# Both heads' value products side by side, the turned maxima and the turned output of an older pair behind them

## The chip, the cores and the metric

The kernel runs on one Trainium2 chip as the same program on its 8 cores, each with its own share of the tokens; the cores don't exchange data. The metric is the device time in microseconds (us) of the slowest core, a median over runs. Engines are named as in the profile: PE is TensorE (matmuls), PEld its weight loads, DVE is VectorE, ACT ScalarE, POOL GpSimd, SP SyncE. PSUM is the memory of 8 banks into which PE writes.

## What is computed

A block of attention and a small MLP, then a feed-forward block, each wrapped in a layer norm and added to its input. The change lies in the attention, whose reference is, per batch of 512 tokens with 16 heads of 64:

```python
q = (_ln(x, lnq_s, lnq_b) @ Wq + bq).reshape(Bq, Sq, H, HD).transpose(0, 2, 1, 3)
k = (_ln(x, lnk_s, lnk_b) @ Wk + bk).reshape(Bq, Sq, H, HD).transpose(0, 2, 1, 3)
v = (_ln(x, lnv_s, lnv_b) @ Wv + bv).reshape(Bq, Sq, H, HD).transpose(0, 2, 1, 3)
scores = jnp.einsum('bhqd,bhkd->bhqk', q, k) / SMAX
p = jax.nn.softmax(scores + mask, axis=-1)
att = jnp.einsum('bhqk,bhkd->bhqd', p, v).transpose(0, 2, 1, 3).reshape(Bq, Sq, AHD)
h = att @ Wo + bo + x
```

Each core does 256 queries against all 512 keys of its batch.

## The kernel before

Each engine has its own instruction list, written out by hand, and the engines meet only at semaphores: a wait holds everything behind it on its engine. Operands are split into a high and a low part (`kh`/`kl`, `qh`/`ql`, `phi`/`plo`, `wqh`/`wql`), so most products are three matmuls.

The 16 heads go in 8 pairs, j = 0 to 7 (`LAST` is 7). A pair passes through these operations, with the profile's line numbers:

- `keys(j)`, `queries(j)` on PE (L235, 3 matmuls each, bank KQ, and bank PV for the queries of pairs 0 and 1); ACT rounds the high parts (L614, L618), DVE makes the low ones (`keys_lo` L808, `queries_lo` L813).
- `scores(j, t)` on PE for the query tile t = 0, 1 (L300, both heads, banks SC and SC+1, for t = 0 also the mask L303); DVE takes the maximum of each row (`maxima`, L824, into `neg`), and after t = 1 a small copy (`maxima_again`, L820).
- `turn_maxima(j)` on PE (L312, 2 matmuls): the maxima are transposed into bank SC. DVE adds a base and writes `shift` (`shift_rows`, L831, releases `shift_made`).
- `shifted(j, g)` on PE: the scores again, transposed, with the shift added (L326 the shift, L340 the products, g = 0, 1 a half of the keys); ACT takes the exponential (`exp`, L626, into `p32`) and rounds it to `phi` (L634); POOL takes the rest as `plo` (L744). For pair 6, g = 1 and pair 7, g = 1 DVE does that (`last_lo`, L863), and for pair 7, g = 0 DVE makes `phi` (L911).
- `values(j, h)` on PE for the head h = 0, 1: 24 matmuls each, 8 times the lines L362, L363, L364, into bank PV. For pair 7 it is `last_values(half)` (L381 to L383).
- `normalise(j)` on DVE (L836, L840, releases `norm_made`), `turn_att(j)` on PE (L392, 2 transposes into bank SC+1), `attention_out(j)` on DVE (L846, into the tile that the profile calls `wqk`, releases `att_made`).

The loop over steps i = 0 to 6 interleaves the pairs: `keys(i+2)`, `scores(i+1, 0)`, `shifted(i, 0)`, `scores(i+1, 1)`, `shifted(i, 1)`, `queries(i+2)`, then the value products of pair i-1 with `turn_maxima(i+1)` and `turn_att(i-2)` between its heads. Keys and queries end with step 5. After the loop come `shifted(7, 0)`, `shifted(7, 1)`, `values(6, 0)`, `turn_att(5)`, `values(6, 1)`, the first projections, `last_values`, and so on.

The waits that matter: `scores(j, 0)` writes banks SC and SC+1, so it waits for `shift_made` of the pair before and, from j = 4, for `att_made` of pair j-4, whose turned output stood in SC+1:

```python
            pe.wait_ge(s["shift_made"], j)
        if j >= 4:
            pe.wait_ge(s["att_made"], j - 3)
```

`shifts(7)`, the start of `shifted(7, 0)`, waits for `shift_made` of pair 7 and then for both exponentials of pair 6. `scores(j, 1)` waits for the first maxima. On DVE each step's list is `maxima(i+1, 0)`, `keys_lo(i+2)`, `maxima(i+1, 1)`, `maxima_again`, `low_halves` (L859, a check of weights), `queries_lo(i+2)`, `shift_rows(i+1)`, `attention_out(i-2)`, `normalise(i-1)`.

Of the kernel before, what the change touches and what calls it, by code (L numbers as in the profile page):

```python
# [90 lines left out]
def build(nc, a, out):  # L91
    with ExitStack() as stack:
# [90 lines left out]
        def tile(t):  # L183
            return slice(t * P, (t + 1) * P)
# [8 lines left out]
        def pv_at(j):  # L193

            return ps[:, PV if j < LAST else SC, 0:PV_END].rearrange("p (h t w) -> p h t w", h=2, w=V1)
# [4 lines left out]
        def is_pair(j):  # L200
            return 0 <= j < PAIRS
# [12 lines left out]
        with nc.Block() as block:  # L214
# [17 lines left out]
            def _(pe):  # L232
# [5 lines left out]
                def keys(j):  # L238
                    if j == 0:
                        pe.wait_ge(s["wk_in"], 16)  # L240
                        pe.wait_ge(s["zk_made"], 1)
                        pe.matmul(ps[:, KQ, :], wk[:, tile(0)], zk[:], start=True, stop=True).then_inc(s["k_out"], 1)
                        return
                    pe.wait_ge(s["wkl_made"], 1)
                    pe.wait_ge(s["zkl_made"], 1)
                    pe.wait_ge(s["kl_made"], j)
                    pe.wait_ge(s["ql_made"], j)
                    w = tile(j)
                    split_product(ps[:, KQ, :], ((wkh[:, w], zkh[:]), (wkl[:, w], zkh[:]), (wkh[:, w], zkl[:])))\
                        .then_inc(s["k_out"], 1)  # L250

                def queries(j):
                    if j == 0:
                        pe.wait_ge(s["wq_in"], 16)
                        pe.wait_ge(s["zq_made"], 1)
                        pe.matmul(queries_at(0), wq[:, tile(0)], zq[:], start=True, stop=True).then_inc(s["q_out"], 1)
                        return
                    pe.wait_ge(s["wql_made"], 1)
                    pe.wait_ge(s["zql_made"], 1)
                    pe.wait_ge(s["ql_made"], j)  # L260
                    if j >= 2:
                        pe.wait_ge(s["kl_made"], j + 1)
                    w = tile(j)
                    split_product(queries_at(j), ((wqh[:, w], zqh[:]), (wql[:, w], zqh[:]), (wqh[:, w], zql[:])))\
                        .then_inc(s["q_out"], 1)

                def value_tile(n):

                    if n == LAST_TILE:
                        pe.wait_ge(s["ql_made"], 2)  # L270

                    if n == 0:
                        pe.wait_ge(s["zv_made"], 1)
                        pe.wait_ge(s["wv_in"], 16)
                    if n == 1:
                        pe.wait_ge(s["v_scales_set"], 1)
                    if n == 2:
                        pe.wait_ge(s["v_hi"], 1)
                    if 3 <= n < LAST_TILE:
                        pe.wait_ge(s["v_lo"], n - 2)  # L280
                    pe.matmul(ps[:, value_bank(n), :], zv[:, tile(n // 2)], wv[:, n % 2 * 512:n % 2 * 512 + 512],  # L281
                              start=True, stop=True).then_inc(s["v_out"], 1)

                def scores(j, t):

                    u = j % SLOTS
                    if t == 0:
                        pe.wait_ge(s["kh_made"], j + 1)
                        pe.wait_ge(s["qh_made"], j + 1)
                        if j == 0:  # L290
                            pe.wait_ge(s["constants_set"], 1)
                            pe.wait_ge(s["v_scales_set"], 1)
                        else:
# [3 lines that stand above are left out]
                    else:  # L297
                        pe.wait_ge(s["max_made"], 2 * j + 1)
                    for h in A_B:
                        ins = pe.matmul(ps[:, SC + h, :], qh[u][HALF[h], tile(t)], kh[u][HALF[h], :], start=True, stop=t > 0)  # L300
                    if t == 0:
                        for h in A_B:
                            ins = pe.matmul(ps[:, SC + h, S - 2:S], mask_row[HALF[h], 0:P], mask_row[HALF[h], P:P + 2],  # L303
                                            start=False, stop=True)
                    ins.then_inc(s["sc_out"], 1)

                def turn_maxima(j):
                    pe.wait_ge(s["max_twice"], j + 1)
                    if j == 0:
                        pe.wait_ge(s["ident_set"], 1)  # L310
                    for t in range(QT):
                        ins = pe.matmul(ps[:, SC, tile(t)], neg[j % 2][:, t, :], ident_r[:], start=True, stop=True)  # L312
                    ins.then_inc(s["max_turned"], 1)
# [15 lines left out]
                def shifted(j, g):  # L329

                    u = j % SLOTS
                    if g == 0:
                        pe.wait_ge(s["kl_made"], j + 1)
                        pe.wait_ge(s["ql_made"], j + 1)
                        shifts(j)
                    for t in range(2):
                        at = tile(2 * g + t)
                        for n, (w, m) in enumerate(((kh[u], qh[u]), (kl[u], qh[u]), (kh[u], ql[u]))):
                            for h in A_B:
                                ins = pe.matmul(ps[:, ST + 2 * g + h, t * OWN_TOKENS:(t + 1) * OWN_TOKENS],  # L340
                                                w[HALF[h], at], m[HALF[h], :], start=False, stop=(t, n) == (1, 2))
                    ins.then_inc(s["st_out"], 1)

                def values(j, h):
                    u = j % 2
                    if j == 0 and h == 0:
                        pe.wait_ge(s["ones_set"], 1)
                        pe.wait_ge(s["v_lo"], 2 * KT)
                    if h == 0:
                        if j < LAST - 1:  # L350
                            pe.wait_ge(s["plo_pool"], 2 * j + 2)
                        else:
                            pe.wait_ge(s["plo_pool"], 2 * j + 1)
                            pe.wait_ge(s["plo_dve"], 1)
                    if j and h == 0 and j < LAST:
                        pe.wait_ge(s["norm_made"], j)
                    for q in range(QT):
                        dst = pv_at(j)[:, h, q, :]
                        for t in range(KT):
                            v = val[:, t, 2 * j + h, :]  # L360
                            ph, pl = (w[u][:, t // 2, h, t % 2, tile(q)] for w in (phi, plo))
                            pe.matmul(dst, ph, v[:, 0:V1], start=t == 0, stop=False)  # L362
                            pe.matmul(dst[:, 0:HD], ph, v[:, V_LO:VW], start=False, stop=False)  # L363
                            ins = pe.matmul(dst, pl, v[:, 0:V1], start=False, stop=t == KT - 1)  # L364
                    ins.then_inc(s["pv_out"], 1)
# [21 lines left out]
                def turn_att(j):  # L387
                    pe.wait_ge(s["norm_made"], j + 1)
                    if j == LAST:
                        pe.wait_ge(s["att_made"], j)  # L390
                    for t in range(QT):
                        ins = pe.transpose(ps[:, SC + 1, tile(t)], att[j % 2][:, t, :], ident[:])  # L392
                    ins.then_inc(s["att_turned"], 1)
# [56 lines left out]
                for i in range(LAST):  # L450
                    if is_pair(i + 2):
                        keys(i + 2)
                    scores(i + 1, 0)
                    if i == 0:
                        value_tile(LAST_TILE)
                    shifted(i, 0)
                    scores(i + 1, 1)
                    shifted(i, 1)
                    if is_pair(i + 2):
                        queries(i + 2)  # L460
                    if is_pair(i - 1):
                        values(i - 1, 0)
                    turn_maxima(i + 1)
                    if is_pair(i - 2):
                        turn_att(i - 2)
                    if is_pair(i - 1):
                        values(i - 1, 1)
                shifted(LAST, 0)
                shifted(LAST, 1)
                values(LAST - 1, 0)  # L470
# [592 lines left out]
```

## Time and profile before

| | us |
|---|---|
| median of 3 runs | 111.66 (111.2 to 112.02) |
| the profiled execution | 111.02 |
| its span, slowest of 8 cores | 109.2 (cores 107.9 to 109.2) |

The profiled execution is 0.64 us under the median, and 1.8 us of its time lie outside the span of the slowest core. The span falls into a head (loads, layer norm, first products) to about 26 us, the loop with a period of 6.3 us to about 67 us, the end of the attention to about 76 us, and the MLP and feed-forward, one chain across the engines, to the end. A timeline row of the profile has the start in us, the duration in us, the engine, line and operation, output and inputs, and in brackets the idle time before it with what ended it. Instructions on one engine are pipelined, so that a row can start before the one ahead has ended.

### The profile page before, as it was taken

What the parts mean: (1) busy time and instruction counts of PE and PEld (TensorE: products, weight loads), DVE (VectorE), ACT (ScalarE), POOL (GpSimd) and SP (SyncE); (2) the same over time, 40 slices, a digit from 0 to 9 for tenths busy, and PEclk for the clock granted to TensorE, in tenths of its full rate; (3) what the DMA queues carried; (4) which work ended last, traced back from release to release, by engine and by line L of the source; (5) the groups of instructions that cost most, each with busy time, mean ns of one, the idle gap of its engine ahead of it and who ended that gap; (6) DMA issues with size and microseconds to landing.
All of it is one profiled execution on the core that took longest, in us unless ns stands there. A gap on an engine that the chain in (4) does not pass through costs nothing.

```text
span 109.2 us, 2509 instructions; the slowest of 8 cores (107.9 to 109.2 us)
## 1 busy us (share of the span) xinstructions
PE 93.6 (86%) x1004; PEld 72.3 (66%) x1004; DVE 80.1 (73%) x174; ACT 67.5 (62%) x95; POOL 50.4 (46%) x48
## 2 busy tenths in 40 slices
PE   0299979799798999999999899988999979899910
PEld 0298433446567788796978789868758438699810
DVE  0355669889859698997979998796465844955962
ACT  4033965474899779595978868998017916752300
POOL 3145896000098938768383867240050222832520
PEclk9999999999999999999999999999999999999995
DMA  1998999850000000000000000000000000000001
GB/s 40 251 275 240 309 341 284 206 177 6 0 0 0 9 0 0 6 3 0 6 0 0 6 0 6 0 0 6 0 0 0 0 0 0 0 6 0 3 6 48
DMA packets 3180, 6.10 MB, mean 56 GB/s; under 512 B 352, under 2 KB 1120, under 8 KB 3168
## 3 DMA queue, kind: packets, MB, share of 16 engines
q1 hardware_dynamic: 2880, 5.77, 18.0%
q10 hardware_dynamic: 288, 0.16, 0.6%
q8 instruction: 9, 0.15, 0.6%
q14 instruction: 3, 0.02, 0.1%
HBM read 5.80 MB, written 0.13 MB: 54 GB/s over the span
## 4 chain that ended last, share of the span: by engine, by line
PE 57%; DVE 17%; POOL 7%; issue 6%; ACT 6%; DMA 4%; POOLq 1%; DVEq 0%; ACTq 0%
PE ps L340 10%; PE ps L235 6%; PE ps L416 5%; PE ps L300 5%; PE ps L281 4%; POOL plo L744 4%; DMA given<-in_given 4%; PE ps L362 3%; PE ps L326 3%; PE ps L363 3%; PE ps L364 3%; PE ps L509 2%; DVE neg L824 2%; PE ps L515 2%; DVE p L987 2%
## 5 line engine op out<-in xcount | busy, mean ns | idle before, releaser
L744 POOL TENSOR_TENSOR plo<-p,phi 128x1024 f16<-128x1024 f32 x14 | 30.0, 2144 | 24.3 <-ACT phi L634 22.1
L824 DVE TENSOR_REDUCE neg<-ps 128x2 fp32r<-128x1024 f32 x16 | 19.6, 1225 | 3.8 <-PE ps L303 3.6
L626 ACT ACTIVATE p<-ps 128x1024 f32<-128x1024 f32 x16 | 16.2, 1020 | 6.8 <-PE ps L340 6.8
L634 ACT ACTIVATE phi<-p 128x1024 f16<-128x1024 f32 x15 | 15.8, 1057 | 1.1
L362 PE MATMUL ps<-val,phi 128*128 128x65 f16 x112 | 11.7, 193 | 0.5 <-POOL plo L744 0.3
L363 PE MATMUL ps<-val,phi 128*128 128x64 f16 x112 | 11.7, 194 | 0.0
L364 PE MATMUL ps<-val,plo 128*128 128x65 f16 x112 | 11.6, 192 | 0.0
L362 PEld LDWEIGHTS ps<-val,phi 128*128 128x128 f16 x112 | 10.3, 96 | 1.1 <-issue 0.8
L363 PEld LDWEIGHTS ps<-val,phi 128*128 128x128 f16 x112 | 10.3, 97 | 0.1
L364 PEld LDWEIGHTS ps<-val,plo 128*128 128x128 f16 x112 | 10.3, 98 | 0.0
L416 PE MATMUL ps<-given 128*128 128x128 f32 x31 | 6.0, 365 | 4.8 <-DMA given<-in_given 4.8
L340 PE MATMUL ps<-qh,kh 64*128 64x256 f32 x64 | 9.8, 304 | 0.0
L340 PE MATMUL ps<-qh,kl 64*128 64x256 f32 x64 | 9.0, 278 | 0.0
L340 PE MATMUL ps<-ql,kh 64*128 64x256 f32 x64 | 9.0, 277 | 0.0
L281 PE MATMUL ps<-wv,zv 128*128 128x512 f32 x16 | 8.2, 615 | 0.8 <-DVE v_scales L871 0.8
L416 PEld LDWEIGHTS ps<-given 128*128 128x128 f32 x31 | 5.3, 194 | 4.8 <-DMA given<-in_given 4.8
L641 ACT ACTIVATE val<-ps,v_scales 128x512 f16<-128x512 f32 x8 | 5.5, 687 | 4.3 <-PE ps L281 4.0
L300 PE MATMUL ps<-kh,qh 64*128 64x512 f32 x32 | 7.9, 488 | 0.3 <-DVE wqk L846 0.3
L859 DVE TENSOR_REDUCE low_max<-wf 128x1 f32<-128x512 uint16 (+1 forms) x9 | 7.1, 795 | 0.0
L420 PE MATMUL ps<-phi 128*128 128x512 f16 x31 | 7.0, 379 | 0.0
L852 DVE SCALAR_TENSOR_TENSOR val<-ps,v_scales,val 128x512 f16<-128x512 f32 x8 | 5.9, 746 | 1.5 <-ACT val L641 1.4
L340 PEld LDWEIGHTS ps<-qh,kh 64*128 64x128 f32 x64 | 6.0, 185 | 1.1
(170 smaller groups left out, 233.5 us busy)
## 6 DMA issues: line engine op xcount, KB each, us to landing
wf<-in_wf SPq DMA_DIRECT2D x11, 256.0 KB, 9.7
wqk<-in_wk SPq DMA_DIRECT2D x1, 512.0 KB, 5.9
wqk<-in_wq SPq DMA_DIRECT2D x1, 512.0 KB, 7.2
wv<-in_wv SPq DMA_DIRECT2D x1, 512.0 KB, 8.2
wo<-in_wo SPq DMA_DIRECT2D x1, 512.0 KB, 13.2
x<-in_x SPq DMA_DIRECT2D x1, 256.0 KB, 3.9
rows<-in_rows SPq DMA_DIRECT2D x1, 192.0 KB, 9.6
w1m<-in_w1m SPq DMA_DIRECT2D x1, 128.0 KB, 12.0
```

Of the source, the lines that this page charges most:

```text
L281: pe.matmul(ps[:, value_bank(n), :], zv[:, tile(n // 2)], wv[:, n % 2 * 512:n % 2 * 512 + 512], start=True, stop=True).then_inc(s["v_out"], 1)
L300: ins = pe.matmul(ps[:, SC + h, :], qh[u][HALF[h], tile(t)], kh[u][HALF[h], :], start=True, stop=t > 0)
L340: ins = pe.matmul(ps[:, ST + 2 * g + h, t * OWN_TOKENS:(t + 1) * OWN_TOKENS], w[HALF[h], at], m[HALF[h], :], start=False, stop=(t, n) == ( ...
L362: pe.matmul(dst, ph, v[:, 0:V1], start=t == 0, stop=False)
L363: pe.matmul(dst[:, 0:HD], ph, v[:, V_LO:VW], start=False, stop=False)
L364: ins = pe.matmul(dst, pl, v[:, 0:V1], start=False, stop=t == KT - 1)
L416: pe.transpose(ps[:, WARM, 0:P], ident[:], ident[:])
L626: act.activation(p32[g][:].rearrange("p h t n -> p (h t n)"), ps[:, ST + 2 * g:ST + 2 * g + 2, :].rearrange("p b n -> p (b n)"), ACT.Exp, ...
L634: act.activation(phi[j % 2][:, g].rearrange("p h t n -> p (h t n)"), p32[g][:].rearrange("p h t n -> p (h t n)"), ACT.Copy).then_inc(s["ph ...
L744: pool.tensor_tensor(plo[j % 2][:, g], p32[g][:], phi[j % 2][:, g], ALU.subtract).then_inc(s["plo_pool"], 1)
L824: dve.tensor_reduce(neg[j % 2][:, t, :].rearrange("p (h w) -> p h w", h=2)[:, :, 0], ps[:, SC:SC + 2, :], AX, ALU.max, negate=True).then_i ...
L859: return dve.tensor_reduce(low_max[:, n:n + 1], wf[:, first:end, :].bitcast(U16)[:, :, ::2], AXY, ALU.max)
```

## The change

Two lines swap places in the loop: `values(i-1, 1)` comes directly after `values(i-1, 0)`, and `turn_maxima(i+1)` and `turn_att(i-2)` follow both. The same instructions run, with the same waits; the code after the loop is unchanged.

```diff
                     if is_pair(i - 1):
                         values(i - 1, 0)
+                        values(i - 1, 1)
                     turn_maxima(i + 1)
                     if is_pair(i - 2):
                         turn_att(i - 2)
-                    if is_pair(i - 1):
-                        values(i - 1, 1)
```

PE, the end of step 3 and the start of step 4, before. L312 is `turn_maxima`, L392 `turn_att`, L362 to L364 the value products, L235 the keys of pair 6, L300 the scores of pair 5.

```order
255 L364 MATMUL ps<-val,plo 128x65
256 L312 MATMUL ps<-ident_r,neg 128x128 [waits max_twice]
257 L312 MATMUL ps<-ident_r,neg 128x128
258 L392 MATMUL ps<-given,att 128x128 [waits norm_made]
259 L392 MATMUL ps<-given,att 128x128
260 L362 MATMUL ps<-val,phi 128x65
...
284 L235 MATMUL ps<-zkh,wkh 128x512 [waits kl_made,ql_made,zkl_made,wkl_made]
285 L235 MATMUL ps<-zkh,wkl 128x512
286 L235 MATMUL ps<-zkl,wkh 128x512
287 L300 MATMUL ps<-kh,qh 128x512 [waits shift_made,att_made,qh_made,kh_made]
```

The same place after the change:

```order
279 L364 MATMUL ps<-val,plo 128x65
280 L312 MATMUL ps<-ident_r,neg 128x128 [waits max_twice]
281 L312 MATMUL ps<-ident_r,neg 128x128
282 L392 MATMUL ps<-given,att 128x128 [waits norm_made]
283 L392 MATMUL ps<-given,att 128x128
284 L235 MATMUL ps<-zkh,wkh 128x512 [waits kl_made,ql_made,zkl_made,wkl_made]
285 L235 MATMUL ps<-zkh,wkl 128x512
286 L235 MATMUL ps<-zkl,wkh 128x512
287 L300 MATMUL ps<-kh,qh 128x512 [waits shift_made,att_made,qh_made,kh_made]
```

Between the last turning matmul and the scores that wait for its readers stood 24 value products and 3 of the keys; now it is the 3 of the keys.

PE, the end of step 5 and the start of step 6, where there are no keys any more, before:

```order
411 L312 MATMUL ps<-ident_r,neg 128x128
412 L392 MATMUL ps<-given,att 128x128 [waits norm_made]
413 L392 MATMUL ps<-given,att 128x128
414 L362 MATMUL ps<-val,phi 128x65
...
437 L364 MATMUL ps<-val,plo 128x65
438 L300 MATMUL ps<-kh,qh 128x512 [waits shift_made,att_made,qh_made,kh_made]
```

and after:

```order
433 L364 MATMUL ps<-val,plo 128x65
434 L312 MATMUL ps<-ident_r,neg 128x128 [waits max_twice]
435 L312 MATMUL ps<-ident_r,neg 128x128
436 L392 MATMUL ps<-given,att 128x128 [waits norm_made]
437 L392 MATMUL ps<-given,att 128x128
438 L300 MATMUL ps<-kh,qh 128x512 [waits shift_made,att_made,qh_made,kh_made]
```

The turned tiles now stand directly ahead of the scores. The end of step 6, ahead of `shifted(7, 0)`, after the change (before, 24 value products stood between the last two lines):

```order
504 L364 MATMUL ps<-val,plo 128x65
505 L312 MATMUL ps<-ident_r,neg 128x128 [waits max_twice]
506 L312 MATMUL ps<-ident_r,neg 128x128
507 L392 MATMUL ps<-given,att 128x128 [waits norm_made]
508 L392 MATMUL ps<-given,att 128x128
509 L326 MATMUL ps<-shift,k_row 128x256 [waits shift_made,exp_made,ql_made,kl_made]
```

The wait for the shift of pair 7 stands right behind the transposes from which it is made. The lists of DVE, ACT, POOL and SP are as they were.

## Rows read from the trace of the kernel before

**Rows 1.** The page: busy time, chain that ended last

```profile
PE 93.6 (86%) x1004; PEld 72.3 (66%) x1004; DVE 80.1 (73%) x174; ACT 67.5 (62%) x95; POOL 50.4 (46%) x48
PE 57%; DVE 17%; POOL 7%; issue 6%; ACT 6%; DMA 4%; POOLq 1%; DVEq 0%; ACTq 0%
```

**Rows 2.** Stretches: each engine's busy time, granted clock, DMA share, GB/s

```profile
42.40:48.70 6.30, 6.30 (x103) 5.19 (x100) 5.62 (x11) 5.00 (x7) 4.33 (x3) 1.00 0.02 4
```

**Rows 3.** Timeline of PE, end of step 3 into step 4

```profile
47.51 0.42 PE L312 MATMUL ps<-ident_r,neg 128*128 128x128 f32 x2
47.76 0.41 PE L392 MATMUL ps<-given,att 128*128 128x128 f32 x2
48.01 0.19 PE L362 MATMUL ps<-val,phi 128*128 128x65 f16 x1
...
48.73 0.48 PE L235 MATMUL ps<-zkh,wkh 128*128 128x512 f32 x1
...
49.61 0.50 PE L300 MATMUL ps<-kh,qh 64*128 64x512 f32 x2
```

**Rows 4.** Timeline of DVE, the same stretch

```profile
46.97 0.16 DVE L820 TENSOR_REDUCE neg<-neg 128x4 fp32r<-128x4 f32 x1
...
47.79 0.48 DVE L813 SCALAR_TENSOR_TENSOR ql<-ps,given,qh 128x256 fp32r<-128x256 f32 x1
48.19 0.41 DVE L831 TENSOR_TENSOR shift<-ps,base 128x256 fp32r<-128x256 f32 x1
48.52 0.54 DVE L846 TENSOR_SCALAR wqk<-ps,v_scales,given 128x256 f32<-128x256 f32 x1
...
50.17 1.23 DVE L824 TENSOR_REDUCE neg<-ps 128x2 fp32r<-128x1024 f32 x1 [0.56 <-PE ps L303]
```

**Rows 5.** Timeline of PE, end of step 5 into step 6

```profile
60.05 0.42 PE L312 MATMUL ps<-ident_r,neg 128*128 128x128 f32 x2
...
61.74 0.50 PE L300 MATMUL ps<-kh,qh 64*128 64x512 f32 x2 [0.30 <-DVE wqk L846]
```

**Rows 6.** Timeline of DVE, the same stretch

```profile
60.73 0.41 DVE L831 TENSOR_TENSOR shift<-ps,base 128x256 fp32r<-128x256 f32 x1
61.06 0.54 DVE L846 TENSOR_SCALAR wqk<-ps,v_scales,given 128x256 f32<-128x256 f32 x1
...
61.72 0.43 DVE L840 TENSOR_TENSOR att<-ps,rz 128x256 f32<-128x256 f32 x1
62.30 1.23 DVE L824 TENSOR_REDUCE neg<-ps 128x2 fp32r<-128x1024 f32 x1 [0.15 <-PE ps L303]
```

**Rows 7.** Timeline of all engines, end of step 6 into `shifted(7, 0)`

```profile
65.45 0.19 PE L364 MATMUL ps<-val,plo 128*128 128x65 f16 x1
65.60 0.44 PE L312 MATMUL ps<-ident_r,neg 128*128 128x128 f32 x2
65.72 1.01 ACT L626 ACTIVATE p<-ps 128x1024 f32<-128x1024 f32 x1
66.08 0.42 DVE L831 TENSOR_TENSOR shift<-ps,base 128x256 fp32r<-128x256 f32 x1
66.93 0.52 PE L326 MATMUL ps<-shift,k_row 32*128 32x256 f32 x8
```

**Rows 8.** Timeline of all engines, end of the attention

```profile
67.91 1.23 DVE L863 TENSOR_TENSOR plo<-p,phi 128x1024 f16<-128x1024 f32 x1 [0.23 <-ACT phi L634]
...
69.24 0.19 PE L362 MATMUL ps<-val,phi 128*128 128x65 f16 x1 [0.17 <-issue]
69.45 0.69 DVE L911 CAST phi<-p 128x1024 f16<-128x1024 f32 x1 [0.31 <-ACT p L626]
70.23 2.14 POOL L744 TENSOR_TENSOR plo<-p,phi 128x1024 f16<-128x1024 f32 x1 [2.19 <-DVE phi L911]
...
71.71 1.74 DVE L863 TENSOR_TENSOR plo<-p,phi 128x1024 f16<-128x1024 f32 x1
...
73.50 0.20 PE L381 MATMUL ps<-val,phi 128*128 128x65 f16 x1 [0.18 <-DVE plo L863]
```

## The prediction

> **What bounds the kernel now.** I read the page first: PE is busy for 86% of the span and holds 57% of the chain that ended last [rows 1]. An average says little here, so next the stretches. In one period of the loop, 6.3 us, PE is busy for all of it at a granted clock of 1.00 (its upper level, 2.4 GHz), while DVE is busy for 5.62, ACT for 5.00 and POOL for 4.33 us [rows 2]. So in steps 2 to 5 PE sets the pace, and the question about this change is not what PE does, since it does the same work, but whether PE must now wait where it did not. For that I went through the timelines of PE and DVE at the three kinds of place where the turned maxima are followed by something that waits for what DVE makes of them.
>
> End of step 3 [rows 3, 4]: L312 starts at 47.51 and ends at 47.93. DVE only takes it up at 48.19, because it is still in the low part of the queries (L813, from 47.79). So DVE's own list, not PE, is last there by 0.26 us. The shift takes until 48.60, `attention_out` from 48.52 to 49.06, and the scores of the next step, which wait for both, start at 49.61. Between 49.06 and 49.61 lies a reserve of about 0.5 us. It exists because 24 value products (48.01 to 48.73) and the keys (48.73 to 49.61) stand between L392 and L300.
>
> End of step 5 [rows 5, 6]: there are no keys ahead of the scores, and the reserve is gone already: PE waits 0.30 us for `attention_out`. That is the pattern I use as a measure. From the start of the shift (60.73) to the start of the scores (61.74) it is 1.01 us when PE waits for it: 0.33 to the start of `attention_out`, 0.54 of it, 0.14 until PE starts.
>
> **What the change does, part by part.**
>
> *Moved back: the turned tiles.* L312 and L392 move behind 24 value products. Those take 0.72 us [rows 3], so L312 starts 0.72 us later, counted from the start of each step. No work comes or goes, and L392 comes 0.25 us after L312 as before.
>
> *Steps 2, 3 and 4 (keys follow).* With step 3 as the example: L312 would start at 47.51 + 0.72 = 48.23 and end at 48.65. DVE starts a shift 0.04 us after L312 ends if it is free (65.60 + 0.44 = 66.04, start 66.08 [rows 7]), and here it is free since 48.27, so the shift starts at 48.69 in place of 48.19. Plus 1.01 us, the scores start at 49.70 in place of 49.61: PE waits 0.09 us. Of the 0.72 us, then, 0.22 are covered by the time in which DVE was late itself, and 0.41 by the reserve. The bounds of this term: nothing, if the reaction of 0.14 us is shorter where PE comes later to the wait, and 0.14 if DVE loses a little more between the two. The value I take is 0.09, three times: 0.27 us. `attention_out` also needs L392, which ends at 48.23 + 0.25 + 0.41 = 48.89, before the 49.02 at which DVE reaches it, so it isn't the later one.
>
> *Step 1* has no `turn_att`, and its scores (of pair 3) wait for no `attention_out`. The shift alone ends about 0.6 us earlier than the pair of them, so I cost it at nothing; the keys hide it.
>
> *Step 5 (no keys).* L312 at 60.05 + 0.72 = 60.77, end 61.19, shift 61.23, scores 62.24 in place of 61.74: 0.50 us. Here nothing covers the move but the 0.22 us of DVE's own lateness. Bounds 0.41 and 0.6, from the same doubts as above.
>
> *Step 6 (the shift of pair 7).* Before, L312 started at 65.60 although the value product ahead of it was issued at 65.45 and others follow at 0.03; PE waited 0.12 us for the second maxima there, and that wait goes. So L312 starts at 65.48 + 0.72 = 66.20 and ends at 66.64, the shift runs from 66.68 to 67.10, and with the reaction of 0.14 us `shifted(7, 0)` starts at 67.24. Before it started at 66.93, shortly after the exponential of pair 6 ended (65.72 + 1.01 = 66.73 [rows 7]), so this wait now ends with the shift and not with the exponential: 0.31 us, between 0.22 (a reaction of 0.05) and 0.37 (the 0.20 us that lie between 66.73 and 66.93).
>
> *What is queued behind the later waits.* On DVE, behind the shift, stand `attention_out`, the two operations of `normalise` and the maxima of the next step. The maxima had 0.56 us of idle time ahead of them [rows 4]; where the shift is as late as it will be everywhere, 0.15 us are left of it [rows 6]. So they still start with PE's scores, and `scores(·, 1)` behind them lose nothing of their own. `normalise` gets its value products 0.5 us earlier, but stands behind the shift, and its reader comes a step later. ACT and POOL follow PE's outputs and shift with them; both idle over 1 us a period [rows 2]. SP has no work there.
>
> *The end of the attention.* So `shifted(7, 0)` is late by 0.27 + 0.50 + 0.31 = 1.08 us. Two branches lead from there to `last_values(1)` at 73.50 [rows 8]. One is exponential, L911, POOL's `plo` (70.23 to 72.37): all driven by PE, 1.08 later. The other is DVE's: shift of pair 7 (0.77 + 0.60 later, 67.45), 0.99 + 0.43 us to the end of `normalise` [rows 6], so L863 starts at 68.87 in place of 67.91, 0.96 later. Behind it come `values(6, 0)`, at 70.20 where PE would be ready at 69.07 + 1.08 = 70.15, and then DVE's last `plo` at 72.67. That last `plo` takes 1.74 us where its twin at 67.91 takes 1.23: it runs beside POOL's until 72.37 and ends 1.08 us after it. If POOL's end is what frees it, it ends 1.08 later, at 74.53; if it merely takes 1.74 us, 0.96 later. I take the first, since POOL's own instruction isn't any longer for the overlap and all the loss lies on DVE.
>
> This is where a rule of the Trainium skill bears. The page SBUF — State Buffer, in its section on the two separate sides, says that DVE with two SBUF inputs and GpSimd share a port pair as an exclusive lock, held for the whole instruction by whichever starts first, the other blocked fully. By that rule the loss is the whole 1.08, by a mere slowing 0.96; the trace agrees with the rule as far as 1.74 = 0.66 of overlap + 1.08 tells.
>
> Behind `last_values` all is one chain, and I find nothing in it that waits for another thing than this. **Sum: 1.08 us.** The profiled execution would go from 111.02 to 112.10, and the median, which lies 0.64 above it, from 111.66 to 112.7. From the bounds: 3 x 0 + 0.41 + 0.22 - 0.12 = 0.5 and 3 x 0.14 + 0.6 + 0.37 = 1.4 us.
>
> **The rivals.**
>
> *Dearer: DVE's reserve of 0.15 us is not enough.* Then the maxima of each step start late, `scores(·, 1)` wait for them, and PE loses a second time in every period. For it speaks that the reserve shrinks from 0.56 to 0.15 us in every step, and that DVE is busy for 5.6 of 6.3 us; against it, that step 5 shows the pattern working. Its price is some 0.15 us in each of the four steps 2 to 5 on top: 1.08 + 0.6 = 1.7 us, 113.4.
>
> *Cheaper: only the places without keys cost.* The reaction of 0.14 us contains the emptied pipeline of PE. If the scores are held up by less than that where the keys are just ending, steps 2 to 4 cost nothing, and the tail gives 0.1 to 0.2 back. Then 0.5 + 0.31 - 0.2 = 0.6 us, 112.3. The three places decide by 0.09 us each, so this is close.
>
> *Faster: PE's waits for the maxima.* The move gives DVE 0.72 us more for the second maxima before PE turns them. Where that wait ended last, this would pay. In step 3 the maxima are ready at 46.97 + 0.16 = 47.13, 0.38 us before L312 needs them [rows 3, 4]; only step 6 shows a wait, of 0.12 us. It would win if the scores found `attention_out` done in every step, which needs DVE to be 0.8 us quicker than rows 5 and 6 show. Its price is 0.12 us at most, plus nothing for fewer changes between kinds of matmul, as the first value product follows L392 at the same 0.25 us as L392 follows L312: 111.5.
>
> The Trainium skill has a rule on this side too: Perfetto Trace Analysis, Matmul Optimizations, wants matmuls back to back in batches, as the engine scales its power with use, and the change makes one batch of 48 out of two of 24. The granted clock in the loop is 1.00 already [rows 2], so by the row this brings nothing; by the rule it would speak for the 111.5 of this rival.
>
> **How the numbers follow.** The forecast of 112.7 gets 0.65, the dearer case 0.13, the cheaper 0.15, the faster 0.05, and 0.02 stay for what I don't see. A measurement of this kernel tells about 1%, 1.1 us, from no change, and the forecast is +0.97%: it lies on the edge. Slower by over 1% has half of the forecast's chance (0.33) and the dearer case, 0.46; within 1% has the other half (0.32), the cheaper case and most of the faster one, 0.51; faster by over 1% keeps 0.03. The range goes from 112.0 to 113.4: the lower bound of the sum lies at 112.2 and the dearer case at 113.4, and the three runs before spread over 0.8 us.
>
> **What the profile after would show.** L300 of steps 3 to 5 with a short wait for DVE's L846; L300 of step 6 with a wait of about 0.8 us for it in place of 0.30; L326 of pair 7 with a wait of 0.3 to 0.4 us for the shift L831; no wait of L312 for L820 from step 1 on. DVE's shift starts 0.04 us after L312 in every step, and idles only 0.15 us ahead of the maxima. The periods of the loop grow from 6.27 to about 6.36 us, and `last_values(1)` starts near 74.6. I am wrong if the waits at L300 don't appear, if `scores(·, 1)` wait for L824 for longer than now, or if the lateness of 1.1 us at pair 7 isn't found at the end of the span.

## The result

The changed kernel takes 112.57 us (median of 4 runs, 112.38 to 113.19) and the kernel before 111.43 us (median of 4, 111.09 to 112.02): ratio 1.013, 95% interval 1.0091 to 1.017. It is slower, by 1.14 us in the medians. The profiled execution took 112.38 us, its span 110.3 us on the slowest core. Now and then an execution of any of these kernels, the one before too, is some per cent longer at a lower clock on some cores; medians here are over all executions, ratios and intervals leave such ones out.

The page of the kernel after, busy times and the chain that ended last, against [rows 1] (the page is that of core 2, the timelines below are core 4's; both span 110.3 us):

```profile
PE 93.4 (85%) x1004; PEld 71.9 (65%) x1004; DVE 80.4 (73%) x174; ACT 67.4 (61%) x95; POOL 50.3 (46%) x48
PE 59%; DVE 18%; POOL 6%; issue 6%; ACT 4%; DMA 4%; POOLq 1%; DVEq 0%; ACTq 0%
```

No engine does more work: the counts of instructions are the same. PE's share of the span fell by a point because the span grew. So the time lies in waits, and the places are those of [rows 3 to 7].

Timeline of PE in the kernel after, end of step 3 into step 4, which answers to [rows 3]:

```profile
48.04 0.42 PE L312 MATMUL ps<-ident_r,neg 128*128 128x128 f32 x2
48.30 0.40 PE L392 MATMUL ps<-given,att 128*128 128x128 f32 x2
48.46 0.48 PE L235 MATMUL ps<-zkh,wkh 128*128 128x512 f32 x1
...
49.52 0.49 PE L300 MATMUL ps<-kh,qh 64*128 64x512 f32 x2
```

and DVE there, against [rows 4] (its line numbers are lower by one, as one line of code went):

```profile
46.78 0.16 DVE L819 TENSOR_REDUCE neg<-neg 128x4 fp32r<-128x4 f32 x1
...
48.50 0.42 DVE L830 TENSOR_TENSOR shift<-ps,base 128x256 fp32r<-128x256 f32 x1 [0.43 <-PE ps L312]
48.84 0.53 DVE L845 TENSOR_SCALAR wqk<-ps,v_scales,given 128x256 f32<-128x256 f32 x1
```

Read them together. L312 ends at 48.46 and the shift starts at 48.50, with 0.43 us of idle time ahead of it: DVE now waits for PE. The second maxima were copied at 46.94, 1.1 us before L312, where they had been ready 0.38 us before it. `attention_out` ends at 49.37, and the scores start at 49.52. In a stream without a wait L300 comes 0.88 us after the first L235 [rows 3]; here it is 1.06, so PE waited 0.18 us, although the short idle stretch has no bracket of its own.

End of step 5 into step 6 in the kernel after, PE and then DVE, against [rows 5, 6]:

```profile
60.81 0.42 PE L312 MATMUL ps<-ident_r,neg 128*128 128x128 f32 x2
...
62.29 0.50 PE L300 MATMUL ps<-kh,qh 64*128 64x512 f32 x2 [0.82 <-DVE wqk L845]
```

```profile
61.26 0.42 DVE L830 TENSOR_TENSOR shift<-ps,base 128x256 fp32r<-128x256 f32 x1 [0.42 <-PE ps L312]
61.60 0.54 DVE L845 TENSOR_SCALAR wqk<-ps,v_scales,given 128x256 f32<-128x256 f32 x1
...
62.84 1.23 DVE L823 TENSOR_REDUCE neg<-ps 128x2 fp32r<-128x1024 f32 x1 [0.15 <-PE ps L303]
```

The wait for `attention_out` went from 0.30 to 0.82 us. The pattern behind the shift is that of before within two hundredths: 61.26 to 62.29 is 1.03 us against 1.01, and the maxima have 0.15 us of reserve.

End of step 6 in the kernel after, timelines in order of time, against [rows 7]:

```profile
66.26 1.01 ACT L625 ACTIVATE p<-ps 128x1024 f32<-128x1024 f32 x1
66.74 0.42 PE L312 MATMUL ps<-ident_r,neg 128*128 128x128 f32 x2
67.19 0.42 DVE L830 TENSOR_TENSOR shift<-ps,base 128x256 fp32r<-128x256 f32 x1 [0.51 <-PE ps L312]
67.87 0.51 PE L326 MATMUL ps<-shift,k_row 32*128 32x256 f32 x8 [0.47 <-DVE shift L830]
```

The exponential ended at 67.27; the shift, at 67.61, is now the last thing that `shifted(7, 0)` waits for. And the end of the attention, against [rows 8]:

```profile
68.53 1.22 DVE L862 TENSOR_TENSOR plo<-p,phi 128x1024 f16<-128x1024 f32 x1
...
70.39 0.69 DVE L910 CAST phi<-p 128x1024 f16<-128x1024 f32 x1 [0.65 <-ACT p L625]
71.17 2.14 POOL L743 TENSOR_TENSOR plo<-p,phi 128x1024 f16<-128x1024 f32 x1 [2.60 <-DVE phi L910]
...
72.46 1.93 DVE L862 TENSOR_TENSOR plo<-p,phi 128x1024 f16<-128x1024 f32 x1
...
74.44 0.20 PE L381 MATMUL ps<-val,phi 128*128 128x65 f16 x1 [0.18 <-DVE plo L862]
```

DVE's last `plo` grew from 1.74 to 1.93 us and again ends 1.08 us after POOL's (73.31 and 74.39).

To compare two traces I don't subtract clock times, as the head differs in length between cores by up to 1.3 us, but take the intervals from scores to scores: the start of L300 (t = 0) of step 1 to that of step 2, and so on, then to L326 of pair 7, then to the second half of the last value products (L381). In us:

| | 1 to 2 | 2 to 3 | 3 to 4 | 4 to 5 | 5 to 6 | 6 to L326 | to L381 |
|---|---|---|---|---|---|---|---|
| before | 6.48 | 6.26 | 6.28 | 6.26 | 5.87 | 5.19 | 6.57 |
| after | 6.44 | 6.38 | 6.38 | 6.37 | 6.40 | 5.58 | 6.57 |
| difference | -0.04 | +0.12 | +0.10 | +0.11 | +0.53 | +0.39 | 0 |

The sum is 1.21 us on the profiled cores; from step 1 to L326 all eight cores lie between 36.34 and 36.39 us before and between 37.54 and 37.57 after.

### The profile page after: what moved, and what is told of

Read it like the earlier page. It is cut to its first block, busy times and chain, and to the rows that moved or that the text cites. A ratio compares the mean times of both kernels' runs of the same rounds, so it can differ in the third digit from the quotient of the medians.

```text
span 110.3 us, 2509 instructions; the slowest of 8 cores (109.1 to 110.3 us)
## 1 busy us (share of the span) xinstructions
PE 93.4 (85%) x1004; PEld 71.9 (65%) x1004; DVE 80.4 (73%) x174; ACT 67.4 (61%) x95; POOL 50.3 (46%) x48
## 4 chain that ended last, share of the span: by engine, by line
PE 59%; DVE 18%; POOL 6%; issue 6%; ACT 4%; DMA 4%; POOLq 1%; DVEq 0%; ACTq 0%
PE ps L340 10%; PE ps L235 6%; PE ps L300 5%; PE ps L416 5%; PE ps L281 4%; POOL plo L743 4%; DMA given<-in_given 4%; PE ps L362 3%; PE ps L363 3%; PE ps L364 3%; PE ps L326 3%; PE ps L508 2%; DVE neg L823 2%; PE ps L514 2%; PE ps L312 2%
## 5 line engine op out<-in xcount | busy, mean ns | idle before, releaser
L362 PE MATMUL ps<-val,phi 128*128 128x65 f16 x112 | 11.1, 193 | 0.3 <-POOL plo L743 0.3
L363 PE MATMUL ps<-val,phi 128*128 128x64 f16 x112 | 11.0, 194 | 0.0
L364 PE MATMUL ps<-val,plo 128*128 128x65 f16 x112 | 11.0, 192 | 0.0
L362 PEld LDWEIGHTS ps<-val,phi 128*128 128x128 f16 x112 | 10.2, 96 | 0.9 <-issue 0.5
L364 PEld LDWEIGHTS ps<-val,plo 128*128 128x128 f16 x112 | 10.3, 98 | 0.0
L300 PE MATMUL ps<-kh,qh 64*128 64x512 f32 x32 | 7.9, 484 | 1.2 <-DVE wqk L845 0.8
L300 PEld LDWEIGHTS ps<-kh,qh 64*128 64x128 f32 x32 | 3.1, 183 | 6.3 <-issue 4.5
```

## The experiments

All times are compared with the kernel before, also those of the two runs that are built from the changed kernel (the swapped waits and the other bank). The theory is that of the prediction: the cost of each step is the path from the turned tile through DVE to what waits for it.

**One tile at a time.** The first run moves only `turn_att`:

```diff
                     turn_maxima(i + 1)
-                    if is_pair(i - 2):
-                        turn_att(i - 2)
                     if is_pair(i - 1):
                         values(i - 1, 1)
+                    if is_pair(i - 2):
+                        turn_att(i - 2)
```

> Only turn_att (L392) goes behind both heads' value products; turn_maxima stays between them. Theory, that each step's cost is the chain from the turned tile through DVE to the scores: the shift is in time again, and the last to arrive is attention_out, which now waits for an L392 that ends 0.72 us later. In steps 2 to 4 L392 would end at 48.89 on the clock of the before trace, attention_out at 49.47, plus 0.14 us 49.61, which is when the keys end: nothing. Step 5: attention_out ends at 62.01, scores at 62.15 in place of 61.74: +0.4 us. Step 6: the shift of pair 7 isn't touched, nothing. Sum +0.4 us against before. Rival, that the 48 value products in one batch are what costs: they are still cut by turn_maxima, so nothing anywhere. Rival, that DVE's list is too full in every step: also +0.1 us in each of steps 2 to 4.

Measured: 111.81 against 111.22 us, ratio 1.0054 (1.0035 to 1.0072), +0.6 us. PE in this run, the scores of step 6:

```profile
61.01 0.41 PE L392 MATMUL ps<-given,att 128*128 128x128 f32 x2
...
62.15 0.51 PE L300 MATMUL ps<-kh,qh 64*128 64x512 f32 x2 [0.73 <-DVE wqk L846]
```

The intervals are 6.49, 6.32, 6.31, 6.32, 6.32 and 5.21: +0.45 us in step 5, nothing in step 6, and +0.06, +0.03 and +0.06 in steps 2 to 4, where I had expected none; the margin there had been 0.00 by my own numbers. The batch is still cut here and costs all the same, so the rival of the batch is out. The small costs in steps 2 to 4 lie between the theory's nothing and the 0.1 us of the rival of DVE's full list. In step 3, though, DVE takes up `attention_out` only after 0.35 us of idle time that L392 ended, so its list wasn't full there; the run after the next tests that rival as a whole.

The second run moves only `turn_maxima`; `turn_att` stands in its place:

```diff
-                    turn_maxima(i + 1)
                     if is_pair(i - 2):
+                        pe.wait_ge(s["max_twice"], i + 2)
                         turn_att(i - 2)
                     if is_pair(i - 1):
                         values(i - 1, 1)
+                    turn_maxima(i + 1)
```

> Only turn_maxima (L312) goes behind both heads' value products, turn_att stands between them (it also waits for the copied maxima, since its bank is still being read until then). Theory of the chain: L312 comes 0.97 us later than before (0.72 plus the 0.25 of L392 that is now ahead of it), so dearer than the change as a whole although less is moved: scores at 49.95 in place of 49.61 in steps 2 to 4, +0.34 us each; step 5 +0.75; step 6 about +0.8 at shifted(7). Sum +2.5 us against before. Rival, that the batch of 48 value products costs: it is cut in two here, so nothing. Rival, that it is attention_out alone that is late: its input is in time here, so nothing in any step.

Measured: 114.65 against 111.22 us, ratio 1.027 (1.022 to 1.0321), +3.4 us in the medians: more than twice the price of the whole change, for a smaller move. The intervals on core 0 are 6.43, 6.63, 6.64, 6.61, 6.64 and 5.97, +2.57 us to L326 against its 36.35, and six of the other seven cores agree within 0.06. The theory's 2.5 is met. What `turn_att` needs was in time here; it is the shift in front of `attention_out` in DVE's list that delays it:

```profile
62.02 0.42 PE L312 MATMUL ps<-ident_r,neg 128*128 128x128 f32 x2
...
63.50 0.50 PE L300 MATMUL ps<-kh,qh 64*128 64x512 f32 x2 [1.06 <-DVE wqk L847]
```

That is the profiled core 1, and it lost another 1.3 us in step 6, to which I come in the last section.

**One step at a time.** Three runs keep the old order but for the steps named (here 1 to 4, then 5, then 6):

```diff
+                    late = i in (1, 2, 3, 4)
                     if is_pair(i - 1):
                         values(i - 1, 0)
+                        if late:
+                            values(i - 1, 1)
                     turn_maxima(i + 1)
                     if is_pair(i - 2):
                         turn_att(i - 2)
-                    if is_pair(i - 1):
+                    if is_pair(i - 1) and not late:
                         values(i - 1, 1)
```

> The new order in steps 1 to 4 only, the old one in steps 5 and 6. Theory: 0.1 us in each of steps 2, 3 and 4 and a gain of 0.05 in step 1, +0.3 us in all, and step 5 and 6 cost what they cost before. Rival of DVE's full list: the lateness adds up from step to step, so that the intervals between the scores of successive steps grow by more than 0.1 us, later ones most, and the sum is +0.6 or more.

Measured: 111.53 against 111.22 us, ratio 1.002 (0.9996 to 1.0044), by itself not told from no change. The trace tells it: intervals 6.45, 6.40, 6.38, 6.38, 5.88 and 5.19, so +0.14, +0.10 and +0.12 with no growth from step to step, and steps 5 and 6 as before. The rival of DVE's full list is out.

> The new order in step 5 only. Theory: there are no keys to cover it, so the whole 0.72 us is seen but for the 0.2 us by which DVE was late itself: the scores of pair 7 wait 0.82 us in place of 0.30, +0.5 us against before, and all after it is as before. Rival, that step 5 is only dear because steps 2 to 4 have used up DVE's reserve: much less than 0.5 us here, as the reserve is whole.

Measured: 111.69 against 111.22 us, ratio 1.0036 (1.001 to 1.0061). Intervals 6.48, 6.27, 6.28, 6.27, 6.39 and 5.18: +0.52 us in this step alone. PE at the scores of step 6:

```profile
60.66 0.42 PE L312 MATMUL ps<-ident_r,neg 128*128 128x128 f32 x2
...
62.14 0.50 PE L300 MATMUL ps<-kh,qh 64*128 64x512 f32 x2 [0.82 <-DVE wqk L849]
```

The same 0.82 us of waiting as in the kernel after, with DVE's reserve untouched in the steps ahead.

> The new order in step 6 only. Theory: the shift of pair 7 is made 0.6 us later and shifted(7, 0) waits for it, +0.3 to 0.4 us at L326, and because POOL's and DVE's last plo follow each other it arrives whole at the last value products: +0.35 us against before. With +0.3 for steps 1 to 4 and +0.5 for step 5 that makes the +1.2 us of the change, if the three parts simply add. Rival, that the end of the attention absorbs part of it, since DVE's own branch is less late: at most half arrives at L381.

Measured: 111.83 against 111.31 us, ratio 1.0043 (1.0013 to 1.0072). The interval to L326 is 5.58, +0.39 us, and from there to L381 6.56 us as before: all of it arrives. DVE's last `plo` in this run:

```profile
72.12 1.92 DVE L866 TENSOR_TENSOR plo<-p,phi 128x1024 f16<-128x1024 f32 x1
```

The parts add: 0.33 (steps 1 to 4, with the small gain of step 1) + 0.52 + 0.39 = 1.24 us by the intervals, against 1.21 for the whole; by the ratios 0.20 + 0.36 + 0.43 = 1.0% against 1.3%, inside their intervals.

**Which wait is last.** In the kernel after, PE began 0.26 us after the shift of pair 7 had ended, where it is 0.14 us between `attention_out` and L300. This run swaps two waits:

```diff
-                    pe.wait_ge(s["shift_made"], j + 1)
                     if j == 0:
                         pe.wait_ge(s["v_lo"], LAST_TILE)
                     else:
                         pe.wait_ge(s["exp_made"], 2 * j)
+                    pe.wait_ge(s["shift_made"], j + 1)
```

> The changed kernel, with the wait for the exponentials put before the wait for the shift at the start of shifted. In the changed kernel PE starts 0.26 us after the shift of pair 7 ends, at scores(7, 0) only 0.14 us after attention_out. Theory, that PE works through one more wait after the shift's: with the shift's wait last, the reaction falls from 0.26 to about 0.14 us, 0.1 us gained at L326 and nothing elsewhere. Rival, that the 0.26 us belong to the first matmul of this kind (weights of 32 rows) after an idle stretch: unchanged 0.26 us.

Measured: 112.57 against 111.31 us, ratio 1.0108 (1.0056 to 1.016), not told from the kernel after by the time. In the trace, DVE and then PE:

```profile
68.13 0.42 DVE L830 TENSOR_TENSOR shift<-ps,base 128x256 fp32r<-128x256 f32 x1 [0.51 <-PE ps L312]
```

```profile
68.70 0.51 PE L326 MATMUL ps<-shift,k_row 32*128 32x256 f32 x8 [0.36 <-DVE shift L830]
```

68.55 to 68.70 is 0.15 us in place of 0.26, and the interval is 5.47 in place of 5.58. So what stands behind a wait in PE's list costs 0.1 us here, although what it asks for is done: in the kernel after the exponential had ended at 67.27, 0.34 us before the shift. The rival, that the 0.26 us belong to this kind of matmul, is out.

> The changed kernel, with the turned output of pair 3 (step 5) in the free half of the bank of the queries, so that the scores of pair 7 need not wait for attention_out but only for the shift. Theory, that in step 5 PE waits for attention_out: the scores of pair 7 start 0.14 us after the shift, about 0.45 us earlier. But DVE reaches the first maxima of pair 7 only when it is through with attention_out and normalise, 0.24 us earlier than now, so half of the gain turns into a wait of scores(7, 1) for the maxima: -0.25 us against the changed kernel from there on, +0.95 against before. Rival, that another wait than attention_out holds the scores back in step 5: no change at all. Rival, that DVE's list has room: -0.45 us kept to the end.

```diff
+        def turned_at(j):
+            return ps[:, KQ, OWN_TOKENS:2 * OWN_TOKENS] if j == 3 else ps[:, SC + 1, 0:OWN_TOKENS]
...
-                            pe.wait_ge(s["att_made"], j - 3)
+                            pe.wait_ge(s["att_made"], min(j - 3, 3))
...
+                    if j == 3:
+                        pe.wait_ge(s["ql_made"], PAIRS)
                     for t in range(QT):
-                        ins = pe.transpose(ps[:, SC + 1, tile(t)], att[j % 2][:, t, :], ident[:])
+                        ins = pe.transpose(turned_at(j)[:, tile(t)], att[j % 2][:, t, :], ident[:])
```

Measured: 112.63 against 111.31 us, ratio 1.0106 (1.004 to 1.0173); the four executions took 111.94, 111.97, 113.3 and 115.58 us, so the median says little. The slowest core of the profiled execution was held up long before these steps, so I read core 2. PE there (L303 is the scores' line in this kernel), then DVE:

```profile
60.70 0.49 PE L303 MATMUL ps<-kh,qh 64*128 64x512 f32 x2 [0.48 <-DVE shift L835]
...
62.63 0.50 PE L303 MATMUL ps<-kh,qh 64*128 64x512 f32 x2
```

```profile
60.02 0.42 DVE L835 TENSOR_TENSOR shift<-ps,base 128x256 fp32r<-128x256 f32 x1 [0.43 <-PE ps L315]
...
61.36 1.22 DVE L828 TENSOR_REDUCE neg<-ps 128x2 fp32r<-128x1024 f32 x1
```

Without the wait for `attention_out` the interval of step 5 is 6.05 us in place of 6.40, and PE now waits for the shift (60.44 to 60.70). It is 0.26 us again and not the 0.14 that I had expected, as another wait stands behind the shift's. DVE reaches the maxima right behind `normalise`, so `scores(7, 1)` start 1.93 us after `scores(7, 0)` and not 1.83 as in the kernel after. In sum -0.35 + 0.10 = -0.25 us, as expected: from step 1 to L326 all eight cores lie between 37.29 and 37.31 us, where they lay between 37.54 and 37.57. The median can't show it. So `attention_out` is the wait that the scores end on in step 5, and with it gone DVE's list lets only a quarter of a microsecond of the gain through.

**POOL beside DVE.** The last run but one tests the lengthened `plo` in the kernel before: POOL drops `plo` of pair 7, DVE makes both, and `normalise(6)` follows them.

```diff
...
                         dve.tensor_copy(phi[LAST % 2][:, 0], p32[0][:]).then_inc(s["phi_dve"], 1)
+                        dve.wait_ge(s["phi_dve"], 1)
+                        dve.tensor_tensor(plo[LAST % 2][:, 0], p32[0][:], phi[LAST % 2][:, 0], ALU.subtract).then_inc(s["plo_dve"], 1)
...
-                    if is_pair(i - 1):
-                        normalise(i - 1)
                     if i == PAIRS - 1:
                         last_lo(LAST, 1, "plo_dve")
+                    if is_pair(i - 1):
+                        normalise(i - 1)
```

> The kernel before, in which DVE makes both plo of pair 7 (POOL none) directly after each other's inputs and normalise(6) comes after them. Theory, that DVE's last plo stands still while POOL's runs: alone it takes 1.23 us in place of 1.74, and last_values(1) start at 73.06 in place of 73.50, -0.44 us. Rival, that the 1.74 us belong to the operation at that place and not to POOL beside it: the two plo on DVE take 1.7 us each and the end comes 0.5 us later than before.

Measured: 111.04 against 111.31 us, ratio 0.9988 (0.996 to 1.0017). DVE:

```profile
69.70 1.23 DVE L913 TENSOR_TENSOR plo<-p,phi 128x1024 f16<-128x1024 f32 x1
...
71.30 1.22 DVE L863 TENSOR_TENSOR plo<-p,phi 128x1024 f16<-128x1024 f32 x1
```

Both take 1.2 us where POOL is silent, and from L326 to L381 it is 6.12 us in place of 6.57: -0.45 us. The rival is out. Only 0.27 of it reach the last turned output (L392 of pair 7), as `xb` (three operations ahead of `attention_out(6)`) was in the way; the last run moves it:

```diff
-                    if i == LAST:
-                        dve.wait_ge(s["rows_in"], 16)
...
                 attention_out(LAST)
+                dve.wait_ge(s["rows_in"], 16)
+                for t in range(QT):
+                    ins = dve.tensor_scalar(xb[:, t, :], x[:, t, :], mv[:, t, 0:1], ry[:, KT + t:KT + t + 1],
+                                            ALU.subtract, ALU.mult)
...
```

> The kernel before with DVE's two plo of pair 7 as in the run e8_before_tail, and DVE's addition of the output bias (xb, three operations, 1.0 us) moved behind its last attention_out, where DVE idled 1.31 us. In e8 the first of the last value products came 0.45 us earlier, but the last turned output only 0.27 us, since xb stood ahead of attention_out(6). Theory: with xb out of the way the whole 0.45 us reach the end of the attention, ratio to before 0.996. Rival: the 1.0 us of xb don't quite fit and hold up the sum that follows, giving back 0.1 to 0.3 us.

Measured: 111.13 against 111.38 us, ratio 0.9988 (0.9967 to 1.0008). DVE in this run:

```profile
76.07 0.60 DVE L923 TENSOR_SCALAR xb<-x,mv,ry 128x128 f32<-128x128 f32 x2
76.70 0.42 DVE L926 TENSOR_TENSOR xb<-xb,rows 128x256 f32<-128x256 f32 x1
77.46 0.42 DVE L958 TENSOR_TENSOR zv<-ps,xb 128x256 f32<-128x256 f32 x1 [0.34 <-PE ps L403]
```

L326 stands at 66.67 in this trace, so the sum with `xb` (77.46) comes 10.79 us after it; before it was 78.17 - 66.93 = 11.24. The 0.45 us are there in the trace, and `xb` fits with 0.34 us to spare. They reach the end of the span, too: from L326 to the last instruction the eight cores take 41.80 to 41.88 us, against 42.24 to 42.29 before. The times don't prove them: the interval holds no change and ends at 0.9967, just short of the 0.996 that I had expected. So this is the fastest kernel by its trace, and clearly faster than the changed one, but not shown faster than the kernel before.

## Why the prediction came out as it did

- **Direction and sum.** Forecast 112.7 us and +1.08, measured 112.57 and +1.14 in the medians; the intervals of the trace give +1.21. That the absolute time came out below the forecast although the change cost more is the baseline: 111.66 was a median of three, with a fourth execution it is 111.43.
- **Steps 2 to 4** were costed at 0.09 us each and cost 0.12, 0.10 and 0.11. The pattern of 1.01 us that I took from step 5 held (48.50 to 49.52). What I missed is at the other end: the first matmul of the keys comes 0.16 us after L392, where a value product came after 0.25, so PE is ready sooner than I thought, by some 0.09 us, and waits 0.18 us and not 0.09. This changes the wait and not the cost, since DVE's chain sets when the scores start.
- **Step 1** was costed at nothing and gained 0.04 us. There L312 is followed after 0.26 us by the keys, as it was by a value product before, so the gain isn't from that; it lies between the first matmul of the keys and the scores, 0.84 us where it was 0.88 or 0.89, on all eight cores. Why, no run shows. (The shift ends 0.46 us before `attention_out` by [rows 6], not "about 0.6"; with the keys ahead of the scores nothing hangs on it.)
- **Step 5**, 0.50 us, cost 0.53, and 0.52 alone.
- **Step 6** is the term that I mis-sized: 0.31 us forecast, bounds 0.22 to 0.37, and 0.39 measured. I took the reaction of 0.14 us from the scores, where the late wait is the last of the list. At L326 another wait stands behind it and the reaction is 0.26; the run with the two swapped gives 0.15 and takes back 0.11 us. DVE took up the shift 0.45 us after the start of L312 and not 0.48, which gives 0.03 us back. The wait of L326 for the shift is 0.47 us, where I had said 0.3 to 0.4.
- **The end of the attention.** Of my two readings, 1.08 whole or 0.96 for a DVE that is merely slower, the first held: POOL's `plo` and DVE's keep 1.08 us between their ends whatever their overlap (0.66 us before, 0.85 after, and 0.52 in the run with only `turn_att` moved, where they end at 72.78 and 73.86), DVE's takes 1.22 us without POOL, and the interval to L381 is 6.57 us before and after. By the exclusive lock of the port pair in the Trainium skill (SBUF — State Buffer, SBUF: two separate sides), DVE's whole instruction would wait until POOL is done. The trace agrees that nearly nothing of it runs meanwhile, but the 1.08 us are less than the 1.22 it takes alone; why some 0.14 us are not repeated, no run here takes apart.
- **The rivals.** The dearer one did not come: the reserve of 0.15 us ahead of the maxima held in every step. The cheaper one failed in steps 2 to 4. The faster one had its mechanism, as no L312 from step 1 on waits for the maxima any more, but there was only one such wait, 0.12 us in step 6, and the shift behind it made it worthless. The Trainium skill's rule on batches (Perfetto Trace Analysis, Matmul Optimizations), to run matmuls back to back, brought nothing here, as the granted clock was at 1.00 before. The two runs in which the batch stays cut cost 0.6 and 2.6 us by their intervals, so the cost doesn't go with the batch.

## What to carry to other kernels

In a list where one engine hardly ever waits, a piece of work can't be moved for free just because the engine does the same amount: look for the instruction that starts another engine's chain, and put the long independent work behind it, not ahead of it. Measure the reserve at each place by itself, since here the same move cost -0.04, 0.1, 0.5 and 0.4 us in four kinds of step. And look for the full pattern of a wait somewhere in the trace of before: step 5 already waited, and its 1.01 us gave the price of steps 2 to 5 within 0.03 us each. In step 6, where another wait stands behind the late one, it was 0.08 us short.

## What the runs showed of the hardware

*Reaction of PE to a semaphore.* From the end of DVE's instruction to PE's start it is 0.26 us when another wait, already met, stands behind the late one (shift to L326, and shift to the scores in the run with the other bank), and 0.15 us at the same L326 when the two are swapped: this difference is shown. Where the wait is the only one it is 0.05 or 0.06 us (in the kernel before, maxima to scores, 45.11 to 45.16, and DVE's last `plo` to L381, 73.45 to 73.50), and 0.14 us (61.60 to 61.74) at the scores, where the late one is the last of four. That it is the number of waits that makes 0.14 of 0.05, no run tests.

*A core's clock fell in a run in which PE only waits more.* In the run with only `turn_maxima` moved, the clock of one core of eight went to its lower level (1.2 GHz) for some 3 us. Core 1, stretches before and in the fall:

```profile
60.00:63.00 3.00, 2.44 (x55) 2.24 (x55) 2.23 (x6) 2.91 (x4) 2.00 (x1) 1.00 0.03 5
63.00:64.00 1.00, 0.50 (x8) 0.40 (x8) 0.87 (x3) 0.35 (x1) 0.70 (x2) 1.00 0.00 0
64.00:65.00 1.00, 1.00 (x19) 0.86 (x20) 0.95 (x1) 0.00 (x0) 1.00 (x1) 1.00 0.00 0
65.00:66.00 1.00, 1.00 (x10) 0.72 (x10) 0.87 (x2) 0.62 (x1) 0.56 (x1) 0.73 0.00 0
66.00:67.00 1.00, 1.00 (x14) 1.00 (x10) 0.92 (x1) 0.91 (x2) 0.00 (x0) 0.50 0.00 0
67.00:68.00 1.00, 1.00 (x18) 0.78 (x17) 0.96 (x3) 1.00 (x2) 0.37 (x1) 0.50 0.00 0
```

and core 0 in the same stretches:

```profile
60.00:63.00 3.00, 2.44 (x55) 2.24 (x55) 2.23 (x6) 2.91 (x4) 2.00 (x1) 1.00 0.02 5
63.00:64.00 1.00, 0.50 (x8) 0.40 (x8) 0.86 (x3) 0.35 (x1) 0.71 (x2) 1.00 0.00 0
64.00:65.00 1.00, 1.00 (x19) 0.87 (x20) 0.95 (x1) 0.00 (x0) 1.00 (x1) 1.00 0.00 0
65.00:66.00 1.00, 1.00 (x14) 0.77 (x14) 1.00 (x3) 0.61 (x1) 0.56 (x1) 1.00 0.00 0
66.00:67.00 1.00, 1.00 (x27) 0.86 (x24) 1.00 (x1) 0.91 (x2) 0.00 (x0) 1.00 0.00 0
67.00:68.00 1.00, 1.00 (x28) 0.90 (x25) 0.85 (x3) 1.00 (x2) 0.36 (x1) 1.00 0.00 0
```

The column after the busy times is the granted clock: 0.50 on core 1 and 1.00 on core 0. On both PE had been busy for the same 2.44 of 3, 0.50 of 1 and 1.00 of 1 us just before, yet only one fell, and its step 6 took 7.31 us in place of 5.97. Of this kernel's four executions three have one or two cores with a mean clock of 0.970 or 0.971 and take 114.21 to 115.12 us; in the fourth all lie at 0.979 or more, and it takes 113.84, 2.6 us above the kernel before, which is what the intervals say. So the rest of the 3.4 us in the medians goes with the clock. Single cores with a mean of 0.971 or less occur elsewhere, but more rarely: in 2 of the 68 executions of the kernel before that were taken beside these runs, in 1 of 12 with the new order in step 6 only, and in 1 of 4 with the other bank (there in the head, where the clock was 0.68 from 10 to 18 us). That the longer waits bring the fall about is likely by these counts, but not shown, and what decides which core falls stays open. In the kernel after, with waits up to 0.82 us, no core left 1.00 between 28 and 76 us.
